# Head preparation of the third layer: fp32 products against three float32r products, and bias rows by one product for all heads

## What was changed

All large products of the preparation are made from float32r parts. ACT rounds a head's weights to an upper part wh3 (in two instructions, 512 and 528 columns), POOL subtracts to get the lower part wl3; the context is split once per preparation (ACT, then DVE); keys and values are written as an upper part by ACT and a lower part by DVE, both from PSUM. kh and vh have one buffer each now, wh3 and wl3 two, bun still three. TensorE makes each product as the three of `PARTS`, and interleaves them in another order.

The score bias no longer has a product per head. DVE sums wk . bq over the head's 128 columns (`bias_keys`, two sums for the 256 rows) into a column of u3, and one fp32 product of u3 with the context gives the rows of all 16 heads at once, near the end of the preparation (`bias_products`). ACT and DVE split it into three bf16 parts on 16 partitions, and three DMAs on SP's queue put them into bt3, now three partitions of 16 heads x 512. The scalars bq . bk and bq . bias_k come from DVE (`bias_scalars`) with a small load of their own; vb3 is accumulated in PSUM over the heads and copied once. The load of a head grows from 1044 to 1172 columns.

```diff
-SPLIT_ROWS = (0, 32, 64)
+BIAS_ROWS = 3
...
-BUN = 4 * D + 4 + H3
+FIRST, SPLIT = 2 * D, 4 * D + H3
+BUN = SPLIT + 4 + D3
...
 # SP
+            for a in range(2):
+                for m in range(a * H3, (a + 1) * H3):
+                    if m >= BUNS:
+                        wait(EH["rest"], m - BUNS)
+                        wait(DH["bias_keys"], m - BUNS)
+                    sp.dma_start(bun[m % BUNS], io[f"heads{m // H3}"][m % H3, :, :]).then_inc(dma_bun[m % BUNS], 16)
+                    if m == a * H3 + BUNS:
+                        sp.dma_start(hb3[:, :, :], io["head_biases"][a, :, :, :]).then_inc(dma_hb, 16)
+                wait(DH["bias_low"], a)
+                for r in range(BIAS_ROWS):
+                    sp.dma_start(bt3[r:r + 1, :, :, :].rearrange("o h b k -> o h (b k)"), bs3[:, r, :]).then_inc(dma_bias, 16)
...
 # PE
+            def head_own(m, name, bank):
+                wait(AH["rounded"], m, 0)
+                wait(GH["low"], m, 0)
+                wait(DH[name], m - 1)
+                for n, (a, b) in enumerate(PARTS):
+                    for kt in range(KT):
+                        last = mm(ps[:, bank, :], head_weights(m, a)["w" + name[0]][:, kt, :], cp3[b][:, kt, :],
+                                  start=n == 0 and kt == 0, stop=n == len(PARTS) - 1 and kt == KT - 1)
...
+            def head_scores(m):
+                wait(AH["rounded"], m, 1)
+                wait(GH["low"], m, 1)
                 wait(DH["keys"], m)
                 wait(AH["scores"], m - 1)
...
+            def head_out(m):
+                wait(DH["values"], m)
                 wait(AH["out"], m - 1)
                 wait(DH["out"], m - 1)
...
+            def bias_products(a):
+                wait(DH["bias_keys"], (a + 1) * H3 - 1)
+                wait(DH["keys"], (a + 1) * H3 - 1)
+                for kt in range(KT):
+                    last = mm(ps[0:H3, 0, :], u3[:, kt, :], cT[:, kt, :], start=kt == 0, stop=kt == KT - 1)
+                last.then_inc(EH["bias"].sem, 1)
...
+                for m in range(first, end):
+                    head_scores(m)
+                    if m + 1 < end:
+                        head_own(m + 1, "keys", 0)
+                    head_out(m)
+                    if m + 1 < end:
+                        head_own(m + 1, "values", 4)
+                    head_rest(m)
+                    if m + 2 == end:
+                        bias_products(a)
...
+                pe.wait_ge(dma_bias, 16 * BIAS_ROWS * (a + 1))
                 attend(a)
...
 # ACT
+            def rounded(m, part):
+                act.wait_ge(dma_bun[m % BUNS], 16 * (m // BUNS + 1))
+                wait(EH["values" if part == 0 else "rest"], m - 2)
+                cols = slice(0, FIRST) if part == 0 else slice(FIRST, SPLIT)
+                copy(wh3[m % 2][:, cols], bun[m % BUNS][:, cols]).then_inc(AH["rounded"].sem, 1)
...
+                copy(cp3[0][:, :, :], cT[:, :, :]).then_inc(AH["ctx_high"].sem, 1)
+                rounded(first, 0)
+                rounded(first, 1)
+                rounded(first + 1, 0)
...
 # DVE
+            def own_low(m, name, k, bank, column, parts):
+                wait(AH["own_high"], m, k)
+                v.scalar_tensor_tensor(parts[1][:, :], ps[:, bank, :], bun[m % BUNS][:, column:column + 1], parts[0][:, :].bitcast(F32),
+                                       ALU.add, ALU.subtract).then_inc(DH[name].sem, 1)
+
+            def bias_keys(m):
...
+                for kt in range(KT):
+                    last = v.tensor_tensor_reduce(uv3[:, kt, :], bun[m % BUNS][:, kt * P:(kt + 1) * P], bun[m % BUNS][:, SPLIT + 4:BUN],
+                                                  1.0, 0.0, ALU.mult, ALU.add, u3[:, kt, h:h + 1])
...
 # POOL
+            def low(m, part):
+                wait(AH["rounded"], m, part)
+                cols = slice(0, FIRST) if part == 0 else slice(FIRST, SPLIT)
+                g.tensor_tensor(wl3[m % 2][:, cols], bun[m % BUNS][:, cols], wh3[m % 2][:, cols].bitcast(F32), ALU.subtract
+                                ).then_inc(GH["low"].sem, 1)
```

More of the change, by code:

```diff
@@ L948, in head_products @@
                 for mt in range(KT):
-                    last = mm(ps[:, 1 + mt, :], w["wqT"][:, mt * P:(mt + 1) * P], kh[t][:, :], start=True, stop=True)
+                    for n, (a, b) in enumerate(PARTS):
+                        last = mm(ps[:, 1 + mt, :], head_weights(m, a)["wqT"][:, mt * P:(mt + 1) * P], kh[b][:, :],
+                                  start=n == 0, stop=n == len(PARTS) - 1)
                 last.then_inc(EH["scores"].sem, 1)
[L951 to L954, removed]
+            def head_out(m):
+                wait(DH["values"], m)
                 wait(AH["out"], m - 1)
@@ new lines, in bias_products @@
+            def bias_products(a):
[4 more added lines that the diff above has]
+                last.then_inc(EH["bias"].sem, 1)
+            def heads_of(a):
+                wait(AH["ctx_high"], a)
+                wait(DH["ctx_low"], a)
+                first, end = a * H3, (a + 1) * H3
+                head_own(first, "keys", 0)
+                head_own(first, "values", 4)
+                for m in range(first, end):
[8 more added lines that the diff above has]
+                        bias_products(a)
@@ L1271, in head_copies, with bias_high @@
                      ).then_inc(AH["out"].sem, 1)
+            def bias_high(a):
+                wait(EH["bias"], a)
+                wait(DH["products"], a)
+                copy(bs3[:, 0, :], ps[0:H3, 0, :], bias=hs3[:, 0:1]).then_inc(AH["bias_high"].sem, 1)
             def heads_of(a):
[L1274 to L1278, removed]
+                first, end = a * H3, (a + 1) * H3
+                copy(cp3[0][:, :, :], cT[:, :, :]).then_inc(AH["ctx_high"].sem, 1)
+                rounded(first, 0)
+                rounded(first, 1)
+                rounded(first + 1, 0)
+                own_high(first, "keys", 0, SPLIT + 1, kh[0])
+                own_high(first, "values", 4, SPLIT + 2, vh[0])
+                for m in range(first, end):
+                    if m + 1 < end:
+                        rounded(m + 1, 1)
+                    head_scores(m)
+                    if m + 1 < end:
+                        own_high(m + 1, "keys", 0, SPLIT + 1, kh[0])
+                    if m + 2 < end:
+                        rounded(m + 2, 0)
+                    head_out(m)
+                    if m + 1 < end:
+                        own_high(m + 1, "values", 4, SPLIT + 2, vh[0])
+                    if m + 2 == end:
+                        bias_high(a)
             def attend(a):
@@ new lines, in heads_of @@
+            def heads_of(a):
+                first, end = a * H3, (a + 1) * H3
+                wait(AH["ctx_high"], a)
+                v.tensor_tensor(cp3[1][:, :, :], cT[:, :, :], cp3[0][:, :, :].bitcast(F32), ALU.subtract).then_inc(DH["ctx_low"].sem, 1)
+                bias_keys(first)
+                own_low(first, "keys", 0, 0, SPLIT + 1, kh)
+                bias_keys(first + 1)
+                own_low(first, "values", 1, 4, SPLIT + 2, vh)
+                for m in range(first, end):
+                    if m + 1 < end:
+                        own_low(m + 1, "keys", 0, 0, SPLIT + 1, kh)
+                    if m + 2 < end:
+                        bias_keys(m + 2)
+                    head_out(m)
+                    if m + 1 < end:
+                        own_low(m + 1, "values", 1, 4, SPLIT + 2, vh)
+                    if m == first + BUNS + 1:
+                        bias_scalars(a)
+                    if m + 2 == end:
+                        bias_parts(a)
+                wait(EH["rest"], end - 1)
+                v.tensor_copy(gb3[:, :, :], ps[:, 3, 0:KT * H3].rearrange("p (k h) -> p k h", k=KT))
+                v.tensor_copy(vb3[:, :], ps[0:H3, 7, 0:D]).then_inc(DH["small"].sem, 1)
@@ L1733, in _ @@
                     dve.wait_ge(a2.sem, a2.end(B))
-                dve.wait_ge(vbz[a], 1)
                 heads_of(a)
-                for t in (EH["rest"], AH["values"], AH["scores"], AH["bias"], AH["out"], GH["bias"]):
+                for t in (EH["rest"], AH["scores"], AH["out"]):
                     dve.wait_ge(t.sem, t.end((a + 1) * H3))
+                dve.wait_ge(dma_bias, 16 * BIAS_ROWS * (a + 1))
                 attend(a)
```

194 lines of the change are left out of this document (94 added, 100 removed).

## The computation

```python
def _cross_attention(q_in, kv_in, wq, bq, wk, bk, wv, bv, wo, bo, bias_k, bias_v):
    qh = (q_in @ wq + bq).reshape(b, q_len, H, K)       # H = 16 heads, K = 128
    kh = (kv_in @ wk + bk).reshape(b, t, H, K)          # t = 64 keys
    vh = (kv_in @ wv + bv).reshape(b, t, H, K)
    kh = jnp.concatenate([kh, broadcast(bias_k)], axis=1)
    vh = jnp.concatenate([vh, broadcast(bias_v)], axis=1)
    logits = einsum('bqhk,bthk->bhqt', qh, kh) / sqrt(K)
    ctx = einsum('bhqt,bthk->bqhk', softmax(logits), vh).reshape(b, q_len, H * K)
    return ctx @ wo + bo
x = x + _cross_attention(layer_norm(x), context, ...)   # twice, then x + MLP(layer_norm(x))
```

## Baseline

| | |
|---|---|
| median of 3 runs (lowest, highest) | 1524.74 us (1524.71, 1525.5) |
| the profiled execution | 1526.7 us |
| its span, first to last instruction | 1524.9 us |
| mean granted TensorE clock | 0.914 |
| busy: PE, PEld, DVE, ACT, POOL | 1317.6, 861.5, 772.2, 556.5, 452.7 us |
| HBM read, written | 45.05 MB, 9.18 MB |

### Its profile

How to read it: one execution, slowest core, us unless ns; L and a number is a source line. 1 busy time by engine, 2 the same in 40 slices (tenths; PEclk the granted TensorE clock), 3 DMA queues, 4 the chain that set the end, 5 groups by cost and what they waited for, 6 DMA issues and landing times.

```text
span 1524.9 us, 21909 instructions
## 1 busy us (share of the span) xinstructions
PE 1317.6 (86%) x7584; PEld 861.5 (56%) x7584; DVE 772.2 (51%) x1613; ACT 556.5 (36%) x1030; POOL 452.7 (30%) x497
## 2 busy tenths in 40 slices
PE   5787874899988799777999899999999899996789
PEld 3676763455554488444555456665555456654667
DVE  6888861655665544222333465553333465545443
ACT  1344441255554545032333232222333222223443
POOL 3566654322301221010222223222222232223222
PEclk8888877799999899956999899999999899997899
DMA  7000005765650200000121100000111100000000
GB/s 246 2 0 0 0 1 91 107 97 84 91 77 13 115 1 1 0 0 0 57 66 61 43 1 0 0 0 13 58 57 57 55 0 0 0 0 1 14 14 28
DMA packets 36843, 55.39 MB, mean 36 GB/s; under 512 B 12518, under 2 KB 29478, under 8 KB 34470
## 3 DMA queue, kind: packets, MB, share of 16 engines
q1 hardware_dynamic: 34566, 53.70, 15.9%
q10 hardware_dynamic: 2208, 0.79, 0.2%
HBM read 45.05 MB, written 9.18 MB: 36 GB/s over the span
## 4 chain that ended last, share of the span: by engine, by line
PE 60%; DVE 5%; ACT 3%; issue 3%; POOL 1%; SPq 0%; DMA 0%; ACTq 0%; DVEq 0%; POOLq 0%
PE ps L1001 7%; PE ps L1026 7%; PE ps L838 5%; PE ps L937 4%; PE ps L854 4%; PE ps L941 4%; PE ps L949 4%; PE ps L958 4%; PE ps L855 2%; PE ps L953 2%; PE ps L726 2%; ACT pT L1069 1%; PE ps L1029 1%; PE ps L997 1%; PE ps L923 1%
## 5 line engine op out<-in xcount | busy, mean ns | idle before, releaser
L1488 DVE TENSOR_REDUCE nm<-ps 128x1 f32<-128x320 f32 x256 | 115.8, 486 | 81.1 <-PE ps L693 78.4
L1962 POOL TENSOR_TENSOR p<-p,sm 128x1024 f32<-128x1024 f32 x32 | 60.8, 1901 | 257.4 <-DVE sm L1696 257.4
L1001 PE MATMUL ps<-g,hT 128*128 (+1 forms) x256 | 127.6, 621 | 0.0
L1026 PE MATMUL ps<-v,pT 128*128 (+1 forms) x512 | 117.2, 382 | 1.7 <-DVE xr L1702 1.7
L693 PE MATMUL ps<-ks,qs 97*128 97x320 bf16 x256 | 77.4, 318 | 33.2 <-DVE nm L1488 15.8
L1069 ACT ACTIVATE pT<-ps 128x512 f32<-128x512 f32 (+1 forms) x80 | 39.0, 530 | 181.4 <-PE ps L1015 177.1
L1026 PEld LDWEIGHTS ps<-v,pT 128*128 128x128 f32 x512 | 94.7, 190 | 14.5 <-DVE xr L1702 2.1
L1072 ACT ACTIVATE pT<-ps 128x512 f32<-128x512 f32 x160 | 85.2, 603 | 46.6 <-PE ps L707 36.2
L1072 ACT ACTIVATE p<-p 128x1024 f32<-128x1024 f32 (+1 forms) x64 | 68.0, 1063 | 64.5 <-DVE p L1688 56.4
L854 PE MATMUL ps<-wb,hid_high 128*128 128x512 f32 x256 | 90.7, 398 | 0.0
L1633 DVE TENSOR_TENSOR br<-ps,bt 65x512 f32<-65x512 f32 x32 | 22.0, 687 | 134.0 <-ACT bt L1069 134.0
(11 more groups left out here) (238 smaller groups left out, 2997.1 us busy)
## 6 DMA issues: line engine op xcount, KB each, us to landing
bun_m<-in_heads SPq DMA_DIRECT2D x32, 522.0 KB, 3.5
ks<-k_parts SPq DMA_DIRECT2D x48, 160.0 KB, 8.1
qs<-q_parts SPq DMA_DIRECT2D x48, 128.0 KB, 7.4
q_parts<-qp SPq DMA_DIRECT2D x8, 384.0 KB, 11.6
k_parts<-kp SPq DMA_DIRECT2D x8, 384.0 KB, 10.9
w<-in_w SPq DMA_DIRECT2D x2, 1024.0 KB, 7.1
xr<-in_x SPq DMA_DIRECT2D x1, 2048.0 KB, 20.2
out<-xr SPq DMA_DIRECT2D x16, 128.0 KB, 1.7
```

Of the source, the lines that this page charges most:

```text
L1001: mm(ps[:, 2 * t + c, :], hT[t][:, kt, :], g3[:, kt, bass.ds(b, 1), c * 512:(c + 1) * 512], start=kt == 0, stop=False)
L1026: mm(o, pT3[half][:, n, :], v3[:, bass.ds(i, 1), 4 * half + n, :], start=half == 0 and n == 0, stop=False)
L1488: v.tensor_reduce(nm1[i % 2][:, t, h:h + 1], ps[:, u % 2, 0:KEYS1], X, ALU.max, negate=True).then_inc(D1t["maxima"].sem, 1)
```

## Expected

The prediction took TensorE's instructions, one after the other, to bound each head's preparation. Savings of 36.3 and 33.9 us in the two preparations, less 1.8 for handovers, made 68.4 us: forecast 1456 us, range 1442 to 1486.

## Timing with the edit

Faster: a run takes 3.5% less time than it did.

The changed kernel takes 1472.3 us (median of four runs, 1469.31 to 1472.6) against 1524.72 us (four runs of the kernel before): a ratio of 0.9647, 95% interval 0.9635 to 0.9659. The forecast was 1456 us with a range of 1442 to 1486. The direction and the range hold; of the 68.4 us expected, 52.4 came, and 1472.3 lies above the band of the main forecast (1442 to 1469). The profiled executions (1526.7 and 1472.57 us) are 54.1 us apart, and the following table splits these by the first and last instructions of each stage (DVE's residual of the stage ahead, its first statistics of the next).

What follows compares the result with a forecast made beforehand.

Steps and rivals of the forecast that it cites:

- main forecast: Whole kernel: 1456 us, between 1442 (6.10 us a slot) and 1469 (slower slots and preparation ends); chance 0.84.
- The slot: Preparation: TensorE's time for one head, the sum of its products, 6.48 us against 9.12 before.
- the scores: Preparation, part of a head's slot: six products of 512 columns at 0.228 us each, done at 1.37 us.
- the tail: End of a head's slot: three products of 256 columns and two one-column fp32 products, 1.00 us against 1.19.
- rival B: Preparation: the three bun buffers become the loop if loads exceed 5.3 us; 7.5 us a slot, 1489 us; chance 0.11.
- C: Preparation: float32r is not a single pass; over 20 us a slot, some 400 us more; chance 0.03 together with A.
- D: Preparation: no difference, DVE, POOL and ACT hand parts over so late that a slot stays near 9.1 us; chance 0.02.
- The load of bun: Preparation: a head's load lands in 3.9 us and ACT waits 0.4 us for it, hidden behind TensorE.
- The start: Start of each preparation: TensorE 3.9 us late, then head 0's keys and values 5.6 us, with half clock after idling.
- The handover: Preparation to attention: bias rows split and sent by three DMAs, 2.2 us after TensorE's end, 0.9 more than before, twice.
- A preparation with its handover: Each preparation: 112.1 us of start, slots, bias product and last slot, then a handover of 2.2 us.
- Rival A: Preparation: weight loads of 0.19 us show beside 33 products; 12.4 us a slot, about 1630 us; chance 0.03 with C.

Runs made afterwards that it cites:

- the last experiment: The changed kernel with two products in place of three for each head's own keys and values: 1443.12 us, ratio 0.9468.
- the run with unused products: The changed kernel, three thin attention products padded to 128 rows, two bias DMAs, plus two unused float32 products ahead of each preparation: 1436.23 us, ratio 0.9412.
- the padded kernel: The changed kernel with all three thin products of the attention padded with zeros to 128 rows, bias rows by 24 DMAs: 1460.08 us, ratio 0.9555.

## Looking back

### Why the prediction was right, and where it was not

- *The slot* was forecast at 6.48 us and is 6.38: the step read in the MLP carried over to other tiles and other column counts. Two of its terms missed in opposite directions, the scores at 1.50 us for 1.37 and the tail at 0.69 for 1.00, so it is closer than its parts. Rivals B, C and D had no part in it; the last experiment shows that even at 5.45 us nothing else decides.
- *The load of bun* lands in 3.8 us (3.9 forecast), and ACT waits 0 to 0.74 us a slot for it (0.4 forecast).
- *The start*: TensorE 3.9 us late as forecast. Keys and values of head 0 took 4.66 us in the first preparation (715.21 to 719.87) and 5.26 in the second (1027.34 to 1032.60) against 5.6. The cause given, half clock after the wait, holds in the second (the run with unused products). In the first it was luck: the clock was 0.50 from the layer ahead on, and the first four instructions of that preparation had paid for it in the kernel before as well.
- *The handover*: 2.65 us after TensorE's end against 2.2.
- *A preparation with its handover* is 112.5 and 113.2 us against 114.3 forecast (112.1 and 2.2). These terms together gave 71.5 us where 68.4 stood.
- *The range* held by luck. 1472.3 lies above the 1469 up to which the main forecast ran with its chance of 0.84, and below 1486 only because half of rival B was added, which had no part in it.
- *The step that failed* is the last clause of the handover's paragraph: "Attention itself keeps its instructions, with 3 rows of bias instead of 65 at the same columns: 0." The instructions are the same and last the same, but 64 products fell under the line between 64 and 65 rows and pay 0.24 us each at their edges. With 16 us there, the sum would have been 52 us. The prediction priced the product by its columns and did not ask when its weight load and the next one's start.
- *Rival A* asked the right question in the wrong stage. Weight loads of 128 rows hide in the preparations (0.230 us a step); those that show are the thin ones in the attention. So what the Trainium skill says there (TensorE: Matmul & The Clock Gate, section The mechanism), that a load runs beside matmuls in flight only where the row groups differ, is not what the rows show: loads over all rows overlap, and loads of 64 rows or fewer between products over all rows do not. The same section also names a background weight buffer as a way to an early load, and the loads over all rows agree with that.
- The kernel before had a sign of this in its trace. Its scalar bias product has one row, and in the timeline its two instructions of 16 columns take 0.32 us to the next line's start (1029.19 to 1029.51). The figure to set beside it, 0.23 where they are full, came only with the padded kernel (994.02 to 994.25).

### What to carry to other kernels

Of a product that is made thinner, look at where its weight load and the next one's start, not only at its columns: between products over the full array, one with 64 rows of contraction or fewer cost 0.24 to 0.27 us here, and rows of zeros took that away (ratio 0.9647 to 0.9444 in all, with the other thin products). Count the transfers that a handover waits for rather than their bytes; SP's queue took 0.6 us for each of those into a single partition. A term put at zero because "the instructions stay" deserves a row like any other.

### What the runs showed that was not expected

The price of thin rows is a step: 1542.9 us with 64 rows (one run), 1546.2 with 33 and 1544.5 with 3, against about 1526 with 65, though the products all last 0.38 to 0.39 us. And a detour through HBM by two transfers (820.19 to 824.02) beat 24 direct ones (819.16 to 835.57).
